# Where the last head's turned probabilities are put and who copies them, in the last stage of a four-part transformer block

**Profile.** One profiled execution on the slowest core, in us unless ns is written; L12 is line 12 of the kernel. 1 busy time (PEld: TensorE's weight loads), 2 busy tenths in 40 slices (PEclk: granted clock), 3 DMA queues, 4 the chain that ended last, 5 costly groups with the idle time before them and its releaser, 6 DMA issues.

```text
span 421.6 us, 10460 instructions
## 1 busy us (share of the span) xinstructions
PE 349.9 (83%) x3332; PEld 270.5 (64%) x3332; DVE 327.9 (78%) x1072; ACT 290.6 (69%) x1241; POOL 268.0 (64%) x222
## 2 busy tenths in 40 slices
PE   3576696988999788999865879999999999999871
PEld 1333454646888677888743667777777777777650
DVE  4749989996473797778766478888888888888975
ACT  2148776977416534555522699999999999999950
POOL 7938969740023676777752277777777777776763
PEclk9779989989999999999967999999999999999996
DMA  7905655500000000000000000000000000000000
GB/s 283 428 9 158 192 151 152 152 0 2 2 2 0 2 1 2 0 2 3 0 2 0 1 2 2 2 2 2 2 2 2 2 3 2 2 3 3 9 19 26
DMA packets 10902, 17.15 MB, mean 41 GB/s; under 512 B 736, under 2 KB 8032, under 8 KB 10720
## 3 DMA queue, kind: packets, MB, share of 16 engines
q1 hardware_dynamic: 10848, 16.49, 11.9%
HBM read 15.96 MB, written 0.52 MB: 39 GB/s over the span
## 4 chain that ended last, share of the span: by engine, by line
PE 37%; POOL 4%; issue 4%; DVE 3%; ACT 2%; DVEq 0%; POOLq 0%
PE ps L776 11%; PE ps L794 7%; PE ps L849 6%; PE ps L829 2%; PE ps L832 2%; PE ps L818 2%; PE ps L820 2%; POOL big_c L461 2%; ACT big_c L1043 2%; PE ps L831 1%; PE ps L658 1%; POOL rstd_a L479 1%; POOL big_a L421 1%; DVE big_c L1388 0%; PE ps L666 0%
## 5 line engine op out<-in xcount | busy, mean ns | idle before, releaser
L1043 ACT ACTIVATE big_c<-ps,nmax 128x128 f32<-128x128 f32 x384 | 137.1, 385 | 4.0 <-DVE nmax L1424 3.9
L461 POOL TENSOR_TENSOR big_c<-big_c,rden 128x1024 f32<-128x1024 f32 x48 | 91.1, 1898 | 28.8 <-DVE rden L1437 28.8
L1043 ACT ACTIVATION_READ_ACCUMULATOR big_c<-ps,nmax 128x1 f32 x384 | 86.0, 224 | 0.0
L1424 DVE TENSOR_REDUCE nmax<-ps 128x2 f32<-128x256 f32 x144 | 66.7, 492 | 2.1 <-PE ps L794 2.0
L895 ACT ACTIVATE big_c<-big_a,nmax 128x128 f32<-128x128 f32 x128 | 49.8, 394 | 16.1 <-DVE nmax L1113 15.6
L776 PE MATMUL ps<-ident,big_c 128*128 128x128 f32 x384 | 51.1, 276 | 6.1 <-ACT big_c L1043 2.0
L776 PEld LDWEIGHTS ps<-ident,big_c 128*128 128x128 f32 x384 | 41.1, 140 | 17.7 <-issue 14.9
L540 PE MATMUL ps<-big_b,nodesT 128*128 128x512 f32 x64 | 35.0, 661 | 14.7 <-DVE big_b L1150 14.7
L794 PE MATMUL ps<-big_b,big_a 32*128 32x256 f32 x384 | 34.3, 423 | 5.3 <-issue 2.3
L387 POOL TENSOR_TENSOR big_a<-big_a,am 128x1024 f32<-128x1024 f32 x16 | 37.5, 2367 | 0.9 <-DMA big_a<-in_fside 0.4
L1452 DVE TENSOR_SCALAR nodesT<-ps,bias_out 128x128 f32<-128x128 f32 x48 | 16.8, 351 | 22.7 <-PE ps L832 21.0
(11 more groups left out here) (185 smaller groups left out, 830.8 us busy)
## 6 DMA issues: line engine op xcount, KB each, us to landing
big_a<-in_fside SPq DMA_DIRECT2D x16, 512.0 KB, 4.5
wd<-in_wd SPq DMA_DIRECT2D x6, 512.0 KB, 5.8
wb<-in_wb SPq DMA_DIRECT2D x1, 2052.0 KB, 15.4
x_all<-in_x SPq DMA_DIRECT2D x1, 512.0 KB, 3.7
ctxT<-in_ctxT SPq DMA_DIRECT2D x1, 512.0 KB, 4.5
rows<-in_rows SPq DMA_DIRECT2D x1, 512.0 KB, 5.7
out<-wb SPq DMA_DIRECT2D x8, 64.0 KB, 1.6
wa<-in_wa SPq DMA_DIRECT2D x1, 320.0 KB, 4.9
```

What stands on the lines that cost most here:

```text
L461: pool.tensor_tensor(p3[:, i % 3, :, :], p3[:, i % 3, :, :], rden3[:, i % 2, :].unsqueeze(2).to_broadcast([T, H3, T]), ALU.mult).then_inc( ...
L1043: act.activation(p3[:, i % 3, 4 * k + h, :], ps[:, bank, col:col + 128], ACT.Exp, bias=nmax3[:, i % 2, 4 * k + h:4 * k + h + 1], accum_out ...
L1424: dve.tensor_reduce(nmax3[:, i % 2, 2 * first:2 * first + 2 * tiles].rearrange("p (j h) -> p j h", h=2), ps[:, bank:bank + tiles, 0:256].r ...
```

**Old kernel.**

| what | value |
|---|---|
| device time, median of 3 | 428.11 us |
| profiled execution: time / span | 423.83 us / 421.6 us |
| mean granted TensorE clock | 0.956 |
| TensorE busy | 349.9 us (83%) |
| VectorE busy | 327.9 us (78%) |
| ScalarE busy | 290.6 us (69%) |
| GpSimd busy | 268.0 us (64%) |
| ScalarE's eviction, L1055, 48 times | 29.3 us busy, 610 ns each |
| VectorE's eviction, L1444, 48 times | 32.8 us busy, 683 ns each |

**Task.**

```python
for c in range(6):
    q = ew[c, 0] * (nodes[in_q] @ We[eq] + be[eq])     # k and v alike
    o = _mha(q, k, v, Wq[c], Wk[c], Wv[c], Wo[c])      # softmax(q k / sqrt(16)) v, per head
    nodes[c] = act_w[c] * o + q
return _layernorm(nodes[5], ln_g, ln_b)                # and x is added to it
```

**Patch.** The turned probabilities of the last head go to bank 7, columns 128 to 255, and no longer to the last quarter of a pair's second bank. VectorE copies them with an instruction of its own behind its copy of the first four heads; ScalarE copies three heads. TensorE's transpose into bank 7 waits for VectorE's copy of the earlier product with v out of that bank, and the turn of a finished node into bank 7 (L807) waits for both of VectorE's copies of the current step. The counts of two semaphores change accordingly.

```diff
-                    for h in range(4):
+                    for h in range(3 if k else 4):
                         last = pe.transpose(ps[:, 2 * first_pair(i) + k, 128 * h:128 * h + 128],
                                             p3[:, i % 3, 4 * k + h, :], ident[:, :])
                     last.then_inc(s["d_pT_ps"], 1)
+                    if k:
+
+                        if i >= 1:
+                            pe.wait_ge(s["d_ctxn"], i)
+                        pe.transpose(ps[:, 7, 128:256], p3[:, i % 3, 7, :], ident[:, :]).then_inc(s["d_pT_ps"], 1)
...
-                        pe.wait_ge(s["d_pT_dve"], i - 2)
+                        pe.wait_ge(s["d_pT_dve"], 2 * (i - 2))
...
                     pe.wait_ge(s["d_ctxn"], min(NI - NB + b + 2, NI))
+                    if back is not None:
+                        pe.wait_ge(s["d_pT_dve"], 2 * back + 2)
...
-                    pe.wait_ge(s["d_pT_dve"], back + 1)
+                    pe.wait_ge(s["d_pT_dve"], 2 * back + 2)
...
-                        act.wait_ge(s["d_pT_ps"], 2 * i - 5 + k)
+                        act.wait_ge(s["d_pT_ps"], 3 * i - 8 + 2 * k)
...
-                    act.wait_ge(s["d_pT_ps"], 2 * i + 2)
+                    act.wait_ge(s["d_pT_ps"], 3 * i + 2)
...
-                    act.activation(p3T[:, 4:8, :], ps[:, 2 * first_pair(i) + 1, :], ACT.Copy).then_inc(s["d_pT_act"], 1)
+                    act.activation(p3T[:, 4:7, :], ps[:, 2 * first_pair(i) + 1, 0:384].rearrange("p (h t) -> p h t", t=T),
+                                   ACT.Copy).then_inc(s["d_pT_act"], 1)
...
-                    dve.wait_ge(s["d_pT_ps"], 2 * i + 1)
+                    dve.wait_ge(s["d_pT_ps"], 3 * i + 1)
...
                     dve.tensor_copy(p3T[:, 0:4, :].rearrange("p h t -> p (h t)"),
                                     ps[:, 2 * first_pair(i), :]).then_inc(s["d_pT_dve"], 1)
+                    if to_finish(at, 7) is not None:
+                        dve.wait_ge(s["e_fin"], to_finish(at, 7))
+                    dve.wait_ge(s["d_pT_ps"], 3 * i + 3)
+                    dve.tensor_copy(p3T[:, 7, :], ps[:, 7, 128:256]).then_inc(s["d_pT_dve"], 1)
```

**Effect.** Change in run time: +1.5%.

The changed kernel takes 432.54 us (median of 6 runs, 429.66 to 434.61) against 426.2 us (6 runs, 423.83 to 429.67) for the kernel before: ratio 1.0154, 95% interval 1.0113 to 1.0195, so it is slower by 6.3 us.

The account below looks back on a forecast made before the run. The prediction took ScalarE to bound the last stage, with TensorE right behind. From 428.1 us it took off 3.5 for the shorter eviction and added 5.4 for the last six steps: 430.0 us, range 424.5 to 433.5.

Parts of the forecast that it names:

- The term of the last items: Last six steps: TensorE holds a finished node's turn until VectorE makes both copies; 0.9 us lost each, 5.4 us in all.
- The gain of 0.11 us in 24 to 42 items: Last stage: ScalarE's eviction, shorter by 128 columns, saves 0.11 us per counted item; 2.6 to 4.6 us off, 3.5 taken.
- The bound that was used: Last stage: TensorE's idle time allows 0.14 us saved per item, hardly any where keys are not computed ahead.
- The new copy of 0.28 us: Last stage: VectorE's added copy, 0.28 us, fits into its idle 0.5 us per item and costs nothing there.
- The way to the other side: Last stage: 0.11 us gained in all items, 5.3 us off; six last steps lose 0.2 us each, 1.2 us; 424.0 us.

**Why the range held, and two of its terms were off.**

The prediction was 430.0 us, 1.9 us slower than before, with 424.5 to 433.5 as its range; the kernel takes 432.54, 6.3 us slower (ratio 1.0154, 1.0113 to 1.0195). The direction and the place of the loss were right. The sum was not: the gain was put at more than three times what came, and the loss too low; both errors lie on the same side. That the time still fell into the range is partly luck: the sum started from 428.1 us, the median of three runs, and six runs of the same kernel give 426.2. Counted from the kernel before, the range reached from 3.6 us faster to 5.4 us slower, and 6.3 us slower is outside it. The outcome, slower by over 1%, had been given a chance of 0.21.

**The main cause is one wait.** In the last six items TensorE has to hold the turn of a finished node until VectorE has copied the turned probabilities, since both are in PSUM bank 7. With that wait alone added to the kernel before (for VectorE's one copy there), and nothing moved, the kernel took 432.45 us against 426.0, ratio 1.0147 (1.0092 to 1.0203): as much as the whole change, within the noise. Between ScalarE's last six evictions the wait alone added 6.00 us and the whole change 7.20; the difference, in which the second copy (0.28 us) holds the turn longer, was not separated further. With the move kept everywhere but in those six items it took 425.82 us against 426.0, ratio 1.001. The Trainium skill, in "PSUM — Partial Sum Buffer", "PSUM bank collisions raise a hardware error", says that two engines must be kept apart by bank and quadrant and not by address, so different columns of one bank need a semaphore too; no run here tried it without one.

**The term of the last items, 0.9 us in each of six steps, 5.4 us in all: right mechanism, too small.** The intervals between ScalarE's last six evictions took 24.56 us instead of 17.36, which is 7.20 us. (Another 0.75 us came behind them; the kernel that kept the move out of these items had 0.51 us of that too, so little of it is the wait's.) The estimate let part of the wait hide in TensorE's slack. It named the output projection and VectorE's node behind the turn, but not that VectorE, for which TensorE waits there, needs just that projection next: the wait closes a circle. VectorE makes its copies, then needs the output projection; that stands behind the turn, which waits for VectorE. In the trace each step pays the time from the end of the copy through turn and projection to VectorE's next instruction, at least 1.10 us, where it paid 0 to 0.51 us before. Over six steps VectorE's idle time before its node instruction grew from 1.34 to 8.18 us. The second part is TensorE's clock: it fell to 1.2 GHz in parts of two steps, as the last section shows, and in these two the idle time was 1.61 and 1.57 us and not 1.10.

**The gain of 0.11 us in 24 to 42 items, 3.5 us in the middle: the step that failed.** Over the 42 intervals between the first and the 43rd eviction, ahead of the last six items, the changed kernel gained 1.06 us, 0.025 us per item. The eviction itself did shrink as forecast, from 610 to 502 ns, and the next exponential started 0.10 us sooner. But at the next item ScalarE waited 0.09 us longer for VectorE's first maximum (0.59 us from one exponential to the next instead of 0.50); what held that maximum is told with the new copy below. The bound that was used, the mean idle time of TensorE (0.14 us per item), says how much TensorE had free, and not that a chain through several engines would get shorter. That chain runs over two steps: last exponential read at 320.49, turn at 320.61, projections, VectorE's node at 322.64, its maximum at 323.41, next exponential at 323.95, then eviction and exponentials until the next such read ends at 327.24: 6.75 us, which is twice the 3.37 us step of the kernel after. It holds one eviction in two steps, so at most half of the 0.11 us counts. That reading is from the trace, and no run tests it alone. It fits a run with the shorter eviction and without VectorE's new copy in the first 42 items (the last six as before), which took 423.37 us: the 42 intervals gained only 2.43 us of the 4.6 that 42 times 0.11 would be.

**The new copy of 0.28 us "fits into VectorE's idle 0.5 us and costs nothing": true for the idle time, but the copy is waited for.** Added to the kernel before, a copy of that size lengthened the 42 intervals by only 0.17 us (the kernel took 427.43 us against 426.0, ratio 1.0033; where the rest of that lies is open). Beside the shorter eviction it took 1.17 us of the 2.43 away. VectorE did not run out of time: with the copy it still idled for at least 0.10 us before every node instruction of these steps. The path that the prediction had at nothing runs through TensorE, whose scores of a new item wait for ScalarE's eviction and for VectorE's copies of the current step, and VectorE's first maximum reads these scores. In the kernel before they started 0.14 us behind the end of the eviction in 32 of 40 steps, and without the copy in 31 of 40. In the changed kernel they never did: in 28 of 40 steps they started 0.25 to 0.26 us behind the end of the new copy. From the start of the eviction to the start of the scores it was 0.78 us on average before, 0.77 in the changed kernel and 0.68 without the copy, so on this path the copy took nearly all that the shorter eviction had given. This is read from the traces; no run changed the scores' wait alone.

**The way to the other side, 424.0 us, with a loss of only 0.2 us per step,** did not come about: of the five intervals between the last six evictions the one that grew least grew by 0.96 us.

What stays open: the profiled executions of all six kernels reach the last stage between 246.3 and 251.6 us. The kernel with nothing but the wait added, the same as before up to that point, was the latest, and the two with the earliest starts were the one before and the one without the copy. The clock granted to TensorE up to that point goes the same way: 0.94 in these two, 0.91 to 0.92 in the three that start at 249.3 to 250.2 us, 0.90 in the latest. That speaks for scatter of the clock, but one profile of each can't show it.

**What to carry to other kernels.**

When a result is moved into a shared PSUM bank, list every instruction that writes that bank and ask where it stands in its engine's order: a wait put ahead of an instruction holds all behind it, and if the engine waited for needs one of those, expect to pay the wait in every step. Do the same for every count that a new instruction is added to: here TensorE's scores waited for the new copy as well. A saving put at 0.11 us per item, of which 0.025 arrived, was outweighed by six such steps of over a microsecond. When two engines are nearly always busy (here ScalarE 98.5% and TensorE 96%), a saving on one of them can bring a fraction of itself; trace the chain over two steps before counting it per step; a bound from mean idle time is an upper bound only. And if the trouble sits in the last few items alone, keep the old way for those; here that brought the kernel back to 425.82 us against 426.0, with no gain that the times show.

**What the runs showed of the hardware.**

Where TensorE was held, its clock fell too. Windows of the kernel before and of the one after (busy us of PE, PEld, DVE, ACT, POOL, then the granted clock), one step of the last items each:

```profile
402.31:405.73 3.42, 2.29 (x29) 1.63 (x28) 2.85 (x11) 2.18 (x12) 2.73 (x3) 1.00 0.07 19
405.73:408.96 3.23, 2.57 (x29) 1.92 (x29) 1.95 (x8) 0.77 (x3) 3.09 (x4) 1.00 0.08 23
```

```profile
403.59:409.43 5.84, 4.51 (x38) 3.04 (x37) 3.93 (x14) 3.59 (x20) 2.88 (x4) 0.71 0.05 14
409.43:413.94 4.51, 2.43 (x29) 1.79 (x28) 2.84 (x12) 2.17 (x12) 2.74 (x3) 1.00 0.06 16
413.94:418.91 4.97, 4.21 (x30) 3.23 (x30) 2.83 (x11) 0.77 (x3) 3.32 (x4) 0.66 0.05 15
```

The kernel before ran these steps at the full 2.4 GHz. After the change two of them were granted 0.71 and 0.66 on average, a part of each at 1.2 GHz; ahead of the first drop TensorE had sat 1.25 and 1.33 us before the finished node's turn in two steps running. The kernel before with nothing but the wait added shows the same, with 0.77 and then 0.50 in its last two intervals, the second wholly at 1.2 GHz:

```profile
410.29:415.61 5.32, 3.34 (x29) 2.61 (x29) 3.43 (x11) 2.28 (x12) 3.59 (x4) 0.77 0.08 25
415.61:419.97 4.36, 4.23 (x29) 3.22 (x29) 2.34 (x8) 0.85 (x2) 2.49 (x4) 0.50 0.01 2
```

In the four kernels without the added wait all five intervals were granted 1.00. What the clock does to one instruction group (timeline of the kernel after, the scores of two steps):

```profile
400.69 0.71 PE L799 MATMUL ps<-big_b,big_a 32*128 32x256 f32 x8
...
406.23 1.24 PE L799 MATMUL ps<-big_b,big_a 32*128 32x256 f32 x8
```

The same eight matmuls take 0.71 us in one step and 1.24 in the next. The Trainium skill, in "TensorE: Matmul & The Clock Gate", Part 1, describes a hardware block that sets TensorE's clock by how busy it has been lately; the traces agree, in that the clock fell in these intervals only where TensorE had been held. A second number: from the end of VectorE's copy at 399.70 to the start of the matmul that waits for it, 399.95, there are 0.25 us, and such a hand-over sits in each turn of the circle.
